# Weight transfers cut into column pieces in an eight-core macaron kernel

**Profiler page.** One profiled execution on the slowest core, in us unless ns is written; L12 is line 12 of the kernel. 1 busy time (PEld: TensorE's weight loads), 2 busy tenths in 40 slices (PEclk: granted clock), 3 DMA queues, 4 the chain that ended last, 5 costly groups with the idle time before them and its releaser, 6 DMA issues.

```text
span 1548.7 us, 18587 instructions; the slowest of 8 cores (1516.6 to 1548.7 us)
## 1 busy us (share of the span) xinstructions
PE 963.9 (62%) x4645; PEld 413.1 (27%) x4645; DVE 601.8 (39%) x1674; ACT 486.5 (31%) x1054; POOL 38.5 (2%) x71
## 2 busy tenths in 40 slices
PE   0056660667863457775277777777777808665576
PEld 0023220223321113332133333333333403222222
DVE  1065411544421213444044444444444524455542
ACT  0142320233311324443044444444444333322231
POOL 1000000000010000000000000000000010000000
PEclk9999885777775776777577777777777658888888
DMA  9913397333246222339733233322222752333322
GB/s 156 219 38 82 97 130 100 82 102 86 64 126 228 49 54 42 64 67 114 125 69 69 69 69 69 69 69 55 55 55 55 218 170 55 96 82 82 75 75 69
DMA packets 224372, 141.15 MB, mean 91 GB/s; under 512 B 195472, under 2 KB 197648, under 8 KB 224080
## 3 DMA queue, kind: packets, MB, share of 16 engines
q1 hardware_dynamic: 193088, 48.25, 17.6%
q0 software_dynamic: 16592, 50.08, 16.7%
q10 hardware_dynamic: 14592, 41.63, 8.0%
HBM read 86.47 MB, written 39.85 MB: 82 GB/s over the span
## 4 chain that ended last, share of the span: by engine, by line
PE 36%; DVE 19%; DMA 13%; issue 11%; ACT 10%; SPq 5%; another core or an unknown queue 3%; ACTq 2%; DVEq 1%; POOL 0%; POOLq 0%
PE pb L601 14%; PE pb L401 6%; PE pb L834 6%; SPq L137 5%; DMA ln_fm_s<-ln_tm 5%; DVE xkm_s L346 4%; ACT probsT_s L762 4%; DVE xrm_s L341 3%; DMA kfm_s<-kpre_s 3%; PE pb L606 2%; PE pb L369 2%; PE pb L753 2%; DMA ln2fm_s<-ln_tm 2%; ACT qsq L207 2%
## 5 line engine op out<-in xcount | busy, mean ns | idle before, releaser
L601 PE MATMUL pb<-warena,ln2fm_s 128*128 128x512 f16 x912 | 228.6, 396 | 114.5 <-DMA ln2fm_s<-ln_tm 114.5
L401 PE MATMUL pb<-warena,kfm_s 128*128 128x512 f16 x560 | 159.9, 450 | 167.8 <-DMA kfm_s<-kpre_s 166.8
L369 PE MATMUL pb<-warena,xrm_s 128*128 128x512 f16 x560 | 144.1, 416 | 122.5 <-DVE stats L211 53.2
L767 DVE TENSOR_TENSOR probsT_s<-probsT_s,gates_sb 128x256 bf16<-128x256 bf16 x272 | 77.4, 289 | 341.7 <-ACT probsT_s L762 326.5
L753 PE MATMUL pb<-qpl_s,kpl_s 65*128 65x128 f16 x816 | 113.9, 271 | 58.0 <-ACT probsT_s L762 51.6
L601 PEld LDWEIGHTS pb<-warena,ln2fm_s 128*128 128x128 f16 x912 | 82.3, 100 | 229.6 <-issue 155.2
L762 ACT ACTIVATE probsT_s<-pb 128x384 bf16<-128x384 f32 x272 | 126.7, 491 | 37.0 <-PE pb L753 33.5
L780 PE MATMUL pb<-vaug_s,probsT_s 128*128 128x65 f16 x816 | 86.5, 229 | 74.2 <-DVE probsT_s L767 42.0
L401 PEld LDWEIGHTS pb<-warena,kfm_s 128*128 128x128 f16 x560 | 61.3, 112 | 263.4 <-issue 228.8
L369 PE MATMUL pb<-warena,xkm_s 128*128 128x512 f16 x560 | 131.1, 389 | 0.0
L379 ACT ACTIVATE r_sb_s<-pb 128x512 f16<-128x512 f32 x70 | 38.8, 595 | 285.0 <-DVE xr_sb L414 142.5
(11 more groups left out here) (90 smaller groups left out, 812.7 us busy)
## 6 DMA issues: line engine op xcount, KB each, us to landing
xr_sb<-xscr POOLq DMA_DIRECT2D x36, 512.0 KB, 4.8
xr_sb<-x ACTq DMA_DIRECT2D x20, 512.0 KB, 5.9
xscr<-xr_sb ACTq DMA_DIRECT2D x19, 512.0 KB, 3.8
xscr<-xr_sb POOLq DMA_DIRECT2D x17, 512.0 KB, 2.9
out<-xr_sb ACTq DMA_DIRECT2D x16, 512.0 KB, 2.6
wqkv<-wqkv POOLq DMA_DIRECT2D x1, 6144.0 KB, 62.5
warena<-wqkv ACTq DMA_DIRECT2D x3, 2048.0 KB, 30.8
warena<-ffn ACTq DMA_DIRECT2D x3, 2048.0 KB, 20.4
```

The source lines that it names most:

```text
L369: t.matmul(pb[bk][:, :], xm[:, gp, c, 128 * ti:128 * (ti + 1)], warena[:, c, woff + 512 * js:woff + 512 * (js + 1)], start=(c == 0), stop= ...
L401: P.op("t", lambda t, bk=bk, c=c, pp=pp, js=js: t.matmul(pb[bk][:, :], kfm[:, pp, c, :], warena[:, c, 2 * DM + 512 * js:2 * DM + 512 * (js ...
L601: P.op("t", lambda t, bk=bk, c=c, par=par, js=js: t.matmul(pb[bk][:, :], ln2fm[:, par, c, :], warena[:, c, 512 * js:512 * (js + 1)], start ...
L767: P.op("v", lambda v, hp=hp, gi=gi: v.tensor_tensor(AP(probsT, hp * 384, [[4 * 384, 128], [256, 2], [1, 128]]), AP(probsT, hp * 384, [[4 * ...
```

**Starting point.**

| | before |
|---|---|
| median of 2 runs (1,548.33 and 1,564.99) | 1,556.66 us |
| profiled execution, its own time | 1,550.32 us |
| its span, slowest core (1,516.6 to 1,548.7 over the cores) | 1,548.7 us |
| TensorE matmuls, busy | 963.9 us, 62% |
| VectorE, busy | 601.8 us, 39% |
| ScalarE, busy | 486.5 us, 31% |
| SyncE's DMA queue (transposes): packets, MB | 193,088, 48.25 |
| GpSimd's DMA queue: packets, MB | 16,592, 50.08 |
| ScalarE's DMA queue: packets, MB | 14,592, 41.63 |
| matmuls of the squared keys with W_v: idle time before them, for their transposes | 166.8 us |

**Reference program.**

```python
# x: (4, 4096, 1024) f32
x = x + 0.5 * ffn(layernorm(x))      # stage 1
x = x + attn(layernorm(x))           # stage 2
x = x + 0.5 * ffn(layernorm(x))      # stage 4, the same weights as stage 1

def ffn(x):                          # x_prev is x moved by one token
    xr = mu_r * x + (1 - mu_r) * x_prev
    xk = mu_k * x + (1 - mu_k) * x_prev
    return sigmoid(xr @ W_r) * (square(relu(xk @ W_k)) @ W_v)

def attn(x):                         # 16 heads of 64
    q, k, v = split(x @ Wqkv + bqkv)             # Wqkv is (1024, 3072)
    q, k = rope(q), rope(k)
    # each token sees the 128 tokens on either side of it
    return softmax(q @ k.T / 8 + mask) @ v @ Wo + bo
```

**Patch.** Each cast and some of the loads become several transfers over column ranges. The four weight casts at the start go in pieces of 256 columns (they were 512 for W_r, 1,024 for the others). The cast of Wqkv into `wqkv16` is cut into six pieces of 512 columns, released two at a time after the second, third and fourth group of stage 1 (it was one transfer, after the second group). The cast into `ffn16`, three transfers released together at j = 6, is cut into six, one in each pass from j = 6 to j = 11. The loads of `wqkv16` into `warena` go in halves. At the second boundary W_r is loaded in halves with a semaphore each, and each weight's load waits for its own part of the last QKV product.

```diff
-    for hf, snw in ((0, "gw0a"), (1, "gw0b")):
-        P.op("g", GD(warena[:, :, 512 * hf:512 * (hf + 1)],
-                     AP(wr_d.tensor, 512 * hf, [[DM, 128], [128 * DM, 8], [1, 512]])),
-             incs=[(snw, 16)])
+    def wchunks(wd, base, n0, n1, sem):
+        for off in range(n0, n1, 256):
+            P.op("g", GD(warena[:, :, base + off:base + off + 256],
+                         AP(wd.tensor, off, [[DM, 128], [128 * DM, 8], [1, 256]])),
+                 incs=[(sem, 16)])
+    wchunks(wr_d, 0, 0, 512, "gw0a")
+    wchunks(wr_d, 0, 512, 1024, "gw0b")
...
-        P.op("g", GD(warena[:, :, i * DM:(i + 1) * DM],
-                     wd.rearrange("(c p) d -> p c d", p=128)), incs=[(nmw, 16)])
+        wchunks(wd, i * DM, 0, DM, nmw)
...
-    P.op("g", GD(warena[:, :, 3 * DM:4 * DM], wo_d.rearrange("(c p) d -> p c d", p=128)),
-         incs=[("gwo", 16)])
+    wchunks(wo_d, 3 * DM, 0, DM, "gwo")
...
-            if mid is not None and gi == 1:
-                mid["tok"] = ("t", P.n("t"))
+            if mid is not None and gi >= 1:
+                mid.setdefault("toks", []).append(("t", P.n("t")))
...
-            P.op("a", AD(AP(warena, part * DM,
-                            [[8 * 4 * DM, 128], [4 * DM, 8], [1, DM]]),
...
+            for hf in range(2):
+                P.op("a", AD(AP(warena, part * DM + 512 * hf,
+                                [[8 * 4 * DM, 128], [4 * DM, 8], [1, 512]]),
...
-            if j == 6:
-                for ii, wd in enumerate((wr_d, wk_d, wv_d)):
-                    P.op("g", GD(ffn16[:, ii * DM:(ii + 1) * DM], wd),
-                         waits=([("t", P.n("t"))] if ii == 0 else []), incs=[("gf6", 16)])
+            if 6 <= j <= 11:
+                cc = j - 6
+                wd = (wr_d, wk_d, wv_d)[cc // 2]
+                off = 512 * (cc % 2)
+                P.op("g", GD(ffn16[:, cc * 512:cc * 512 + 512],
+                             AP(wd.tensor, off, [[DM, DM], [1, 512]])),
+                     waits=[("t", P.n("t"))], incs=[("gf6", 16)])
...
+        for hf, sn4 in ((0, "aw4r"), (1, "aw4r2")):
+            P.op("a", AD(AP(warena, 512 * hf, [[8 * 4 * DM, 128], [4 * DM, 8], [1, 512]]),
+                         AP(ffn16.tensor, 512 * hf,
+                            [[3 * DM, 128], [128 * 3 * DM, 8], [1, 512]])),
+                 waits=([("t", t_qkv_js.get(0, t_qkv_last[0])), ("gf6", g_ffn16[0])]
+                        if hf == 0 else []),
...
-                 waits=([("t", t_qkv_last[0]), ("gf6", g_ffn16[0])] if i == 0 else []),
+                 waits=[("t", t_qkv_js.get(i, t_qkv_last[0]))],
...
-    P.op("g", GD(wqkv16[:, :], wqkv_d), waits=[s1_mid.get("tok", ("t", 0))],
-         incs=[("gq6", 16)])
+    mtoks = s1_mid.get("toks", [("t", 0)])
+    for cc in range(6):
+        off = 512 * cc
+        P.op("g", GD(wqkv16[:, off:off + 512],
+                     AP(wqkv_d.tensor, off, [[3 * DM, DM], [1, 512]])),
+             waits=[mtoks[min(cc // 2, len(mtoks) - 1)]], incs=[("gq6", 16)])
```

More of the change, by code:

```diff
@@ L126, in build_nc @@
     P = Prog(nc)
-    STREAMS = (["am", "awq0", "awq1", "awq2", "aw4r", "aw4k", "aw4v", "ylb"] +
+    STREAMS = (["am", "awq0", "awq1", "awq2", "aw4r", "aw4r2", "aw4k", "aw4v", "ylb"] +
                [f"sl{i}" for i in range(8)] + [f"gl{i}" for i in range(8)] +
@@ L142, in build_nc @@
     g_ffnw3 = []
-    for hf, snw in ((0, "gw0a"), (1, "gw0b")):
-        P.op("g", GD(warena[:, :, 512 * hf:512 * (hf + 1)],
-                     AP(wr_d.tensor, 512 * hf, [[DM, 128], [128 * DM, 8], [1, 512]])),
-             incs=[(snw, 16)])
-    g_ffnw3.append([("gw0a", 16), ("gw0b", 16)])
+    def wchunks(wd, base, n0, n1, sem):
[5 more added lines that the diff above has]
+    wchunks(wr_d, 0, 512, 1024, "gw0b")
+    g_ffnw3.append([("gw0a", 32), ("gw0b", 32)])
     for o, i in ((wqkvb_sb[:, :], wqkvb_d), (wob_sb[:, :], wob_d), (C_sb[:, :, :], cos_d),
@@ L556, in emit_attn_stage @@
         t_qkv_last = [0]
+        t_qkv_js = {}
         def load_x(tl):
@@ L570, in emit_attn_stage @@
             snq = f"awq{part}"
-            P.op("a", AD(AP(warena, part * DM,
-                            [[8 * 4 * DM, 128], [4 * DM, 8], [1, DM]]),
-                 AP(wqkv16.tensor, part * DM,
-                    [[3 * DM, 128], [128 * 3 * DM, 8], [1, DM]])),
-                 waits=[("t", t_s1.get(wkey, t_s1_mm)), g_qkv16], incs=[(snq, 16)])
+            for hf in range(2):
+                P.op("a", AD(AP(warena, part * DM + 512 * hf,
+                                [[8 * 4 * DM, 128], [4 * DM, 8], [1, 512]]),
+                     AP(wqkv16.tensor, part * DM + 512 * hf,
+                        [[3 * DM, 128], [128 * 3 * DM, 8], [1, 512]])),
+                     waits=([("t", t_s1.get(wkey, t_s1_mm)), g_qkv16] if hf == 0 else []),
+                     incs=[(snq, 16)])
             g_qkv.append((snq, P.n(snq)))
@@ L630, in emit_qkv @@
             t_qkv_last[0] = toks[-1]
+            if j == NT - 1:
+                t_qkv_js.update({0: toks[1], 1: toks[3], 2: toks[5]})
             v_evac[j] = ev[5]
@@ L887, in emit_attn_stage @@
                 load_x(j + 5)
-        g_w4 = []
-        for sn4, i in (("aw4r", 0), ("aw4k", 1), ("aw4v", 2)):
+        rhalf = []
+        for hf, sn4 in ((0, "aw4r"), (1, "aw4r2")):
+            P.op("a", AD(AP(warena, 512 * hf, [[8 * 4 * DM, 128], [4 * DM, 8], [1, 512]]),
+                         AP(ffn16.tensor, 512 * hf,
+                            [[3 * DM, 128], [128 * 3 * DM, 8], [1, 512]])),
+                 waits=([("t", t_qkv_js.get(0, t_qkv_last[0])), ("gf6", g_ffn16[0])]
+                        if hf == 0 else []),
+                 incs=[(sn4, 16)])
+            rhalf.append((sn4, P.n(sn4)))
+        g_w4 = [rhalf]
+        for sn4, i in (("aw4k", 1), ("aw4v", 2)):
             P.op("a", AD(warena[:, :, i * DM:(i + 1) * DM],
                          ffn16[:, i * DM:(i + 1) * DM].rearrange("(c p) d -> p c d", p=128)),
-                 waits=([("t", t_qkv_last[0]), ("gf6", g_ffn16[0])] if i == 0 else []),
+                 waits=[("t", t_qkv_js.get(i, t_qkv_last[0]))],
                  incs=[(sn4, 16)])
```

**Effect.** The kernel now needs 3.8% less time.

The changed kernel takes 1,489.3 us (median of 11 runs) against 1,548.8 us before (median of 10). The ratio is 0.962, 95% interval 0.959 to 0.965: 59 us, or 3.8%, faster. 1,484 us was forecast.

The account below looks back on a forecast made before the run. The prediction took TensorE to be bounded, where the change acts, by DMA transposes sharing the DMA engines with bulk weight transfers. Savings of 30 + 33 + 8 + 2 = 73 us took 1,557 to 1,484 us, range 1,452 to 1,518.

Parts of the forecast that it names:

- FFN weight cast: Cast into ffn16, output product of tile 3 to tile 5: of about 37 us lost, 4 stay lost, 33 us saved.
- Cast of Wqkv: Transposes of stage 1 half groups beside this cast: of 50 us lost, 20 stay lost, 30 us saved.
- Start: First transpose, 26 us beside the last weight casts, passes sooner with rows a quarter as long: 8 us saved.
- The boundaries: The two boundaries move the same bytes: 2 us saved, an estimate without a profile row of its own.
- The way it could have ended slower: Casts cost by rows: three Wqkv pairs each hold transposes like the whole, about 1,657 us; slower by over 2%: 0.03.

**Why the prediction was right, and what in it was not.**

**The main cause.** The gain comes from releasing the two big f32-to-f16 weight casts in parts spread over the stage, so that the DMA transposes, which TensorE waits for, no longer meet a 6 MB transfer that takes 55 to 63 us as a whole. The cast of the FFN weights during attention is the larger part: with it alone put back (three transfers at once) the kernel took 1,528.9 us, about 43 us of the 59 gone, and two passes of the attention loop took 108 to 111 us again in place of 75. That it is the spreading and not the shorter rows is shown from both sides: six pieces with the shorter rows but released together lost the same two passes (105 to 111 us, 1,521.3 us in all), and full-length rows released over six passes kept them at 75 us.

**The forecast of 1,484 us, faster.** Measured 1,489 us, faster by 59 us; 73 had been forecast from a time before of 1,557 us, the median of two runs, which ten runs put at 1,549. The time lies well inside the stated range of 1,452 to 1,518. The base was 8 us too high and the gain 14 us too big, so the nearness of the two times flatters the sum.

**FFN weight cast, 33 us saved: right, and for the reason given.** The stretch is 34 us shorter in the trace. A 1 MB piece is issued when the output product is done (657.3 us on core 2), lands 12.1 us later, and the transpose of q is issued at 678.8 us and takes 2.1 us to issue, where it took 21.6. The other five pieces on that core landed 12 to 13 us after their issue as well. Each passes under the QKV product (13 us), as the forecast said.

**Cast of Wqkv, 30 us saved: mis-sized; it saved 16.** The forecast first worked out 25 us lost if each pair of pieces met the transposes as the whole did, and then took 20 because rows of a sixth the length should let the transposes' small packets through in between. That last step is the one that failed. On the slowest core 36 us are lost in three half groups. Rows of full length, released in three parts at the same points, lost 29, near the 25, and the kernel took 1,480.6 us, no more than with short rows. The transposes landed 12 to 14 us after their issue beside the short rows and 5 to 13 beside the full ones, so the short rows saved nothing here. Short rows released all at once lost 44 of the 50 us: the first transpose passed in 26 us in place of 52, but the cast was still running when the next transpose came, and held that for 20 us. What a transpose gains by passing early is lost again as long as bulk bytes are still queued ahead of the work that follows. With the cast whole again the kernel took 1,506.2 us, 19 us more.

**Start, 8 us saved because shorter rows let the first transpose pass the weights: about right.** 7 us in the trace: on the slowest cores the first transpose takes 14 us in place of 26, though it is issued 1 us later. Here the rows were shortened and no release was spread, so the shorter rows are the likely cause. The cuts at the start were not undone by themselves, so this is read from the traces (5 to 9 us in all seven kernels that have them) and not shown by an experiment.

**The boundaries, 2 us saved: wrong in sign.** The forecast counted bytes, which are the same. The boundary into attention became 6 us longer: six loads in place of three keep ScalarE's instruction stream for 26.5 us in place of 8.6, ahead of the normalisation that the first QKV product waits for. With the loads whole again that stretch was back at its old length (37 to 40 us, where the changed kernel takes 43 to 49). The second boundary did not move in the trace (0.1 us over the whole stretch up to the first product of the last stage).

**The way it could have ended slower,** that a cast costs by its rows and not by its bytes, did not come: the pieces of the Wqkv cast, released in pairs of 2 x 1,024 rows, landed 21.4 us after their issue in the median, a third of the 62.5 us that the whole with its 1,024 rows took. (By that rule a pair would even have taken twice as long as the whole, where the forecast counted it once.)

**What stays open.** Traced stretches give 51 us up to the last stage and the timed runs 59; the one trace of the kernel before can't settle where the rest comes from. In the runs that undid one cast each, 43 and 19 us came back (43 with an uncertainty of about 7 from the two intervals), a little more than the 34 and 16 of the traces. In the traces the short rows lose 6 to 8 us more than full rows beside the Wqkv cast, as the later landing of the transposes there says; why they land later was not followed up, and the intervals of the two times overlap.

**What to carry to other kernels.**

Where small latency-critical transfers share the DMA engines with a bulk transfer, release the bulk in parts of which each is through before the next critical transfer is issued; place each part by what TensorE has to do meanwhile (here 10 to 13 us under a 13 us product). For both casts here, cutting rows shorter without spreading the release in time brought little, and full-length rows did as well once the release was spread (1,474.5 us with full rows for the FFN cast and the loads whole); only at the start do the traces speak for shorter rows. Count the issue time of every extra transfer on the engine that issues it: if that engine also does the next stage's first step, fewer and larger transfers are better there.

**What was not expected of the hardware.**

- A cast of a fully contiguous matrix from DRAM to DRAM goes in packets of 19 to 30 KB, 4.4 us each on an engine before the change; in column pieces of 512 it goes in packets of 1 KB at 0.14 us. Both are about 7 KB per us of a packet's time. On the slowest cores the two transposes beside the first released third of the cast landed after 13.1 us beside packets of 19 KB and 13.7 beside packets of 1 KB.
- Issuing the same bytes from ScalarE's queue as twice as many loads held that engine three times as long: 26.5 us for six loads of 1 MB against 8.6 for three of 2 MB (24 to 27 and 6 to 11 us over the eight cores).
- With rows of a quarter of the length at the start, transposes passed the weights in the trace: the first one was done at 68.1 us (54.15 + 13.94), while the four pieces of the last weight, issued from 14.8 us on, landed 64.2 us after their issue in the median, at about 80 us. Before, the transpose was done at 79.3 us, just after the last weight (issued at 7.9 us, landed 70.6 us later).
